# A decoder kernel in which strided cross-attention projects keys and values head by head, self-attention fuses its weights the other way round, and VectorE adds one of two causal masks

### What is the reference?

```python
# step 1: self-attention, 16 heads of 16; the down (256x1024) and up (64x16) weights have nothing between them
q_lat = (x @ Wq_down).reshape(b, t, H, L); q_c = einsum('bthl,ld->bhtd', q_lat, Wq_up_c)   # k, v likewise
scores = where(causal, einsum('bhqd,bhkd->bhqk', q, k) * scale, -inf)
y = softmax(scores) @ v @ Wc
# step 2: strided cross-attention, 8 heads of 32, 361 context rows
Q, K, V = q @ Wq + bq, ctx @ Wk + bk, ctx @ Wv + bv
scores = where((src - head) % 8 != 0, -1e30, Q K^T / sqrt(32))     # head h sees rows h, h+8, ... alone
out = softmax(scores) @ V @ Wo + bo
# step 4: linear attention in 16 pairs of batches
```

### Which lines change?

In the setup of self-attention the two factors of L403 change places: `up` is stationary (32 columns), `down` moves (256 columns), and the result is the transposed weight, which is copied out and turned back by 12 transposes. The ten small loads of `up` become one, the loads of `down` have a semaphore each so that each fusion starts with its own, and the rows of batch 0 are loaded ahead of two of them. The mask of the first scores leaves TensorE; VectorE adds a table `later_keys` instead, from PSUM `A` to a new SBUF tile `masked`, and takes the maximum from there after the rotary products. The weights of later stages are loaded stage by stage over five periods.

```diff
+                for k, name in enumerate(("L0_attn_Wq_down", "L0_attn_Wk_down", "L0_attn_Wv_down")):
+                    sp.dma_start(down[:, k, :, :], w[name].rearrange("(h l) c -> l h c", l=P)).then_inc(down_in[k], 16)
...
+                def fuse(k):
+                    pe.wait_ge(down_in[k], 16)
+                    for h in range(HEADS // 2):
+                        m, g = divmod(h, 4)
+                        last = nc.tensor.matmul(A[32 * g:32 * g + 32, k, m * D:(m + 1) * D], up[:, k, :, :].rearrange("p two d -> p (two d)"),
+                                                down[:, k, h, :], start=True, stop=True)
...
-                    for h in range(HPG):
-                        nc.tensor.matmul(A[:T, h, 0:G * T].rearrange("p (j t) -> p j t", t=T), causal[:],
-                                         identb[:].unsqueeze(1).to_broadcast([T, G, T]), start=True, stop=False, skip_group_check=True)
...
-                        pe.wait_ge(max_ready, at(later(b, 1), 1, 1))
+                        pe.wait_ge(masked_ready, at(later(b, 1), 1, 1))
...
+                    nc.vector.tensor_tensor(masked[:].rearrange("p h (j t) -> p h j t", t=T), A[:T, :, 0:G * T].rearrange("p h (j t) -> p h j t", t=T),
+                                            later_keys[:].unsqueeze(1).unsqueeze(1).to_broadcast([T, HPG, G, T]), ALU.add).then_inc(masked_ready, 1)
```

```diff
-                        last = nc.tensor.matmul(K[g][:, 0:NH * KPH], wk[:, c, g * P:(g + 1) * P], ctxT[:, k, c, :, 0:KPH],
-                                                start=(c == 0), stop=(c == KC - 1))
+                    for g in range(KC):
+                        for c in range(KC):
+                            for lane in range(LANES):
+                                head = LANES * g + lane
+                                last = nc.tensor.matmul(KT[HD * lane:HD * (lane + 1), g * KPH:(g + 1) * KPH], wk[:, c, HD * head:HD * (head + 1)],
+                                                        ctxT[:, k, c, head, 0:KPH], start=(c == 0), stop=(c == KC - 1))
...
+                            for two in range(2):
+                                head = 2 * p + two
+                                o = KC * T + head * HD
+                                last = nc.tensor.matmul(QV[SLOT * two:SLOT * two + KPH, o:o + HD], ctxT[:, k, c, head, 0:KPH],
+                                                        wv[:, c, HD * head:HD * (head + 1)], start=(c == 0), stop=(c == KC - 1))
```

More of the change, by code:

```diff
@@ L380, in body @@
                         rows(later(b, 4))
-                    if b[1] < 0:
-                        for held in later_weights[b[1] - FIRST::-FIRST]:
-                            held.load(sp)
                     if has(-1):
                         residual(later(b, -1))
+                    if -1 <= b[1] < LOW:
+                        for held in later_weights[b[1] + 1]:
+                            held.load(sp)
                     if has(-3):
@@ L397, in _, with turn_fused @@
                     pe.sem_inc(sem, per * LEAD)
-                pe.wait_ge(w_in, W_ALL)
[L399 to L406, removed]
+                pe.wait_ge(up_in, 32)
+                def fuse(k):
[4 more added lines that the diff above has]
+                                                down[:, k, h, :], start=True, stop=True)
+                    last.then_inc(fused, 1)
+                def turn_fused(k):
+                    pe.wait_ge(turned_w_ready, k + 1)
+                    for c in range(KC):
+                        for m in range(KC):
+                            o = c * D + m * P
+                            last = nc.tensor.transpose(C[k][:, o:o + P], turned_w[:, k, m * D + c * P:m * D + (c + 1) * P], ident[:])
+                    last.then_inc(fused_turned, 1)
+                fuse(0)
+                fuse(1)
+                turn_fused(0)
+                fuse(2)
+                turn_fused(1)
+                turn_fused(2)
+                pe.wait_ge(w_in, W_ALL)
+                pe.wait_ge(fused_sb, 3)
                 pe.wait_ge(const_ready, 1)
@@ L733, in body @@
                     if has(1):
-                        maxima(later(b, 1))
+                        mask(later(b, 1))
                     if has(2):
                         rope(later(b, 2))
+                    if has(1):
+                        maxima(later(b, 1))
                     if has(-1):
@@ L958, in mix @@
                     pe.wait_ge(v_ready, at(b, 1, 1))
[L959 to L960 removed]
+                    pe.wait_ge(r_ready, at(later(b, -1), 1, 1))
                     for p in range(PAIRS):
[L962 removed]
+                        last = nc.tensor.matmul(AV[:T, p * PW:(p + 1) * PW], pT[:, p, :], v_bd[k][:, p, 0:PW], start=True, stop=True)
                     last.then_inc(av_done, 1)
@@ L975, in project_out @@
                     for c in range(KC):
-                        last = nc.tensor.matmul(S[:T, 1, 0:D], yT[:, c, :], wo[:, c, :], start=(c == 0), stop=(c == KC - 1))
+                        last = nc.tensor.matmul(AV[:T, D:2 * D], yT[:, c, :], wo[:, c, :], start=(c == 0), stop=(c == KC - 1))
                     last.then_inc(o_done, 1)
@@ L2348, in body @@
                         gain(later(b, -1))
-                        keep(later(b, -1))
                     if has(0):
@@ L2362, in body @@
                     if has(0):
+                        keep(b)
                         clip(b)
```

162 lines of the change are left out of this document (76 added, 86 removed).

### Where does the old version spend its time?

How to read it: one execution, slowest core, us unless ns; L and a number is a source line. 1 busy time by engine, 2 the same in 40 slices (tenths; PEclk the granted TensorE clock), 3 DMA queues, 4 the chain that set the end, 5 groups by cost and what they waited for, 6 DMA issues and landing times. The chain is left out here.

```text
span 2356.5 us, 58544 instructions
## 1 busy us (share of the span) xinstructions
PE 2059.4 (87%) x20310; PEld 1546.7 (66%) x20310; DVE 1374.0 (58%) x3422; ACT 1012.0 (43%) x2009; POOL 931.9 (40%) x978
## 2 busy tenths in 40 slices
PE   6999997999979894995799977999999999995666
PEld 4666665777768883774788865666766676663333
DVE  1344443455548774443455545677777777764998
ACT  0444442333321111442343433555555555542997
POOL 0111111111116774333554512566556655652343
PEclk9999998999989996997798987999999999996555
DMA  6110101555532213993433301111011011000111
GB/s 200 52 31 26 31 28 46 203 206 205 205 107 61 53 50 111 300 288 111 118 99 90 84 26 43 33 35 31 27 35 35 25 32 35 27 12 20 52 58 45
DMA packets 157645, 192.77 MB, mean 82 GB/s; under 512 B 28517, under 2 KB 141160, under 8 KB 157559
## 3 DMA queue, kind: packets, MB, share of 16 engines
q1 hardware_dynamic: 147287, 189.03, 25.6%
q0 software_dynamic: 10272, 2.62, 0.6%
HBM read 140.74 MB, written 77.51 MB: 93 GB/s over the span
## 5 line engine op out<-in xcount | busy, mean ns | idle before, releaser
L2944 DVE TENSOR_REDUCE xa_kq<-xa_A 100x4 f32<-100x1444 f32 x128 | 212.6, 1661 | 157.8 <-PE xa_A L2613 157.8
L2847 POOL TENSOR_TENSOR xa_prob<-xa_prob,xa_exp_bias 121x1600 f32<-121x1600 f32 x64 | 228.9, 3576 | 41.1 <-ACT xa_prob L2772 41.1
L2772 ACT ACTIVATE xa_prob<-xa_A 121x1600 f32<-121x1600 f32 x96 | 144.5, 1505 | 233.9 <-PE xa_A L2640 233.9
L1409 POOL DMA_INDIRECT slot_rows<-rt_x_again,rt_slot_u x150 | 155.2, 1035 | 66.4 <-issue 60.3
L2640 PEld LDWEIGHTS xa_A<-xa_q2T,xa_kqT 17*121 17x121 f32 x3072 | 92.3, 184 | 46.7 <-issue 29.5
L696 DVE TENSOR_REDUCE sa_kq<-sa_A 100x16 f32<-100x1600 f32 x32 | 58.4, 1826 | 105.0 <-PE sa_A L457 105.0
L2613 PE MATMUL xa_A<-xa_kqT 16*100 16x361 f32 x1024 | 112.4, 508 | 6.8 <-ACT xa_prob L2772 6.8
L654 POOL TENSOR_TENSOR sa_kq<-sa_rot_c,sa_rot_s 100x128 f32<-100x128 f32 x32 | 16.6, 518 | 245.0 <-DVE sa_rot_s L689 245.0
L2872 POOL TENSOR_TENSOR xa_o_rstd<-xa_o_var,xa_power 100x1 f32<-100x1 f32 x32 | 17.8, 557 | 240.1 <-DVE xa_o_var L2984 240.1
L2640 PE MATMUL xa_A<-xa_q2T,xa_kqT 17*121 17x100 f32 x3072 | 108.5, 278 | 4.8 <-DVE xa_kq L2944 4.2
L1655 POOL DMA_INDIRECT contrib<-ex_y,ex_place_u x64 | 62.4, 975 | 119.3 <-ACT ex_y L1707 106.8
(11 more groups left out here) (353 smaller groups left out, 5319.4 us busy)
## 6 DMA issues: line engine op xcount, KB each, us to landing
ex_w<-in_w13T SPq DMA_DIRECT2D x64, 352.0 KB
contrib<-xs_zero SPq DMA_DIRECT2D x30, 640.0 KB
la_rows<-contrib SPq DMA_DIRECT2D x16, 1200.0 KB
xs_ctxT<-in_ctxT SPq DMA_DIRECT2D x32, 512.0 KB
xa_rows_t<-in_ctx SPq DMA_DIRECT2D x96, 121.0 KB
ex_w<-in_w2T SPq DMA_DIRECT2D x64, 176.0 KB
slot_rows<-xs_zero SPq DMA_DIRECT2D x32, 272.0 KB
ex_x_t<-slot_rows SPq DMA_DIRECT2D x64, 136.0 KB, 6.0
```

Of the source, the lines that this page charges most:

```text
L1409: nc.gpsimd.indirect_dma_start(slot_rows, bass.IndirectOffsetOnAxis(slot_u[:, k, n:n + 1], 0), x_again[:, k, :], None, bounds_check=SLOTS ...
L2772: nc.scalar.activation(prob[:, n, :].rearrange("p (h a) -> p h a", h=HPG), A[:ROWS, :, 0:G * T], ACT.Exp, scale=EXP_SCALE).then_inc(exp_re ...
L2847: nc.gpsimd.tensor_tensor(chunk, chunk, exp_bias[:, n, :].unsqueeze(1).to_broadcast([ROWS, HEADS, T]), ALU.mult).then_inc(biased, 1)
L2944: nc.vector.tensor_reduce(kq[:T, k, NCH, 4 * j:4 * j + 4, DH:DH + 1].rearrange("p h o -> p (h o)"), A[:T, :, 0:src_len], axis=AXIS_X, op=A ...
```

### What were the times without the change?

| | |
|---|---|
| median of 3 runs | 2366.11 us (2358.11 to 2367.19) |
| profiled execution, its span | 2358.36 us, 2356.5 us |
| TensorE busy | 2059.4 us, 87% |
| VectorE, ScalarE, GpSimd busy | 58%, 43%, 40% |
| self-attention | about 0 to 398 us |
| strided cross-attention | about 400 to 692 us |
| linear attention | about 1100 to 1350 us |

### Faster or slower?

Change in run time: -6.4%.

| | before | after |
|---|---|---|
| median | 2366.18 us of 10 runs (2347.84 to 2373.64) | 2211.77 us of 10 runs (2203.4 to 2215.6) |
| profiled execution, its span | 2358.36 us, 2356.5 us | 2216.04 us, 2214.1 us |
| VectorE busy | 58% | 65% |

The ratio is 0.9356, 95% interval 0.9329 to 0.9384: 154 us less by the medians and 142.4 us by the spans, where I had forecast 126. Of the 22 us the spans hold 16 (142.4 against 126); the rest is that the profiled execution after is 4 us slower than its median and that I had added 2 us.

A forecast was written before the change was run, and what follows sets the result against it. TensorE was taken to bound the self-attention and strided loops; gains of 21 (setup), 26 (mask), 74 (strided) and 5 us (linear attention) sum to 126, from 2358.4 to 2232 us, given as 2234; range for 8 in 10: 2208 to 2268.

The forecast's parts named there:

- Bound: Self-attention and strided cross-attention loops: TensorE busy at least 95%, so work leaving its order shortens the period.
- Setup: Start of self-attention: loop begins at 17.6 us instead of 39.2, last fusion 1.8 us; gain 21 us, bounds 16 and 23.
- Mask: Self-attention: four matmuls a batch (0.81 us) leave TensorE, VectorE's addition takes 1.83 us; gain 26 us, bounds 14 and 29.
- Keys and values: Strided cross-attention, per period: keys 0.82 us instead of 2.55, values 1.28 us instead of 1.80.
- Change of shape: Strided cross-attention: three more steps between whole array and groups a period, 0.1 us each, 0.3 us, bounds 0 and 0.45.
- Other chains: Strided cross-attention: chains through ScalarE and VectorE have some 0.2 us slack at 6.2 us and bound below 5.7 us.
- Rival (b): Small matmuls all run at the 26 ns floor and chains bound at 5.7 us: 2215 us; chance 0.17.
- Queue (c): Strided cross-attention: table clearing and context fill the DMA queue, period stays 8.5 us: 2306 us; chance 0.05.
- Clock (d): Strided loop: TensorE's clock stays at 1.2 GHz, period's work 12.4 us: slower, 2430 us; chance 0.03.
- Linear attention: Key-value product moves into TensorE's first wait, `keep` moves to idle VectorE; 0.4 us a period, gain 5 us, bounds 0 and 8.

### Why the prediction came out as it did

**Bound.** Right: both loops were TensorE's, and what left its order shortened them.

**Setup.** 21 us forecast, 20.4 us by the loop's start and 22.7 us by exchange with the mask undone. The four groups at once, 1.8 us a fusion, measured 1.93. The 2.3 us between the two figures had no term: from the loop's start to its first weighted values are 30.2 us before and 27.6 us with the new setup and the old mask. Most of that is records at half speed, which last longer before. Eight transposes of `kq` still took 1.54 us at 58.66 us before, and 0.85 us at 35.85 us there. For this early part only durations tell the clock: its column reads 1.00 over the fusion, where a record took 0.215 us, twice the 0.112 us of the earlier trace rows.

**Mask.** 26 us forecast, 26.5 us by undoing it. The addition from PSUM took 1.82 us for 1.83, and the wait behind it is under 0.1 us.

**Keys and values.** Here the sum failed, in size. Keys: 26 ns a record forecast, 14.4 measured; the row that I took the price from has the same 32 stationary columns but 100 moving ones, so its 26 ns are about a quarter of what 100 columns cost, and 46 columns cost less than half of that. Values: 40 ns forecast, 25.6 measured. The 40 ns are what a record costs alone (42.5 in the run that orders them by halves). The term left out that two halves run at once, though the setup's term had used just that for four groups. Together 0.82 us a period, 26 us over 32 periods.

Of the Trainium skill's rule (TensorEngine Tiling, Instruction Overhead, 60 cycles for each matmul) the prediction said that it would make the values 0.8 us. They took 0.82, but not for that reason. The run in two orders shows that this is no fixed price: the same records cost 42.5 or 25.6 ns, and the keys 32 or 14.4. Nor do the 26 ns of the earlier trace rows bear it out, as the prediction said: those records move 100 columns each and go four at a time.

**Change of shape.** 0.3 us forecast for three more steps. By the starts, turned rows cost 0.06 us more than before, turned probabilities 0.09, the output projection 0.07 and the product with the values 0.05: 0.27 us. So 8.52 - 0.36 - 2.09 - 0.98 + 0.27 = 5.36 us, and 5.30 and 5.38 were measured. Over 32 periods that is 102 us; the stage gained 97.4, and its start at half clock takes the difference.

**Other chains.** "Below 5.7 us these chains bound" was wrong: at 5.3 us TensorE has no idle time. Rival (b) had the values' price right, the keys' nearly twice too high, and this floor wrong. That its total of 143 us fits the 142.4 measured is luck: its 90 us for the stage are 7 too few, and its 5 us for linear attention, with 3 us lost in the stages it put at nothing, are 9 too many.

**Queue (c).** Its demand was there, 0.94 of the DMA engines, and bound nothing; moving 0.9 MB a batch out of the stage changed no period.

**Clock (d).** It is no case of the whole loop, but it is real at its start: 19 us at half clock, 5 to 6 us lost. The sum had no term for it. Before the change the stage opened with 5 us of wide keys, and the clock was back when they ended.

**Linear attention.** 5 us forecast, nothing found. The product's move is worth 0.1 to 0.2 us a period, where I had 0.4. Part of the wait for the denominators' weights is left: in a period of the changed kernel the moved product starts at 1173.26 us and the denominators at 1173.83, 0.57 us later, where the next such product takes 0.31. The copy's move takes away TensorE's wait for the normalisation, which is 0.2 us a period with neither edit and 0.33 to 0.53 us with the products alone moved; the kernel with the products alone moved took 19 us more than the one with both. It also put the copy beside GpSimd's additions, where it takes 2.1 us instead of 0.7; VectorE's idle time hides that.

**What stays open.** Why a stretch at half clock falls in one linear-attention period and not in the next is not settled; most such stretches cost about 3 us and the longer ones 4.5 to 5 us, and their number goes along with much of the scatter: linear attention took 302.6 us with one within its loop, 310.3 and 310.7 with three and 317.6 with four. In the setup, the new order of the factors and the new order of the loads were not tried apart.

### What carries over to other kernels?

Price a small matmul by its columns, and then by what its neighbours do. At full clock a float32 record alone took about 0.87 ns for each stationary or each moving column, whichever were more: 40 ns (32 stationary, 46 moving), 43 ns (46 and 32), 111 ns (128 and 64). Neighbours that write different groups of partitions took that time together (four with 32 stationary and 100 moving columns 86 ns, by the single starts in the weighted values of self-attention), so order the records so that they do, and divide. Cutting a wide product down to the heads that are needed pays here although it doubles the matmuls, since with 128 stationary columns a record cost 109 ns though only 64 were moved through. Two edits that look separate can be one: try each without the other before either is called free.

### What did the runs show of the hardware?

- Small fp32 matmuls at full clock, by start to start: 14.4 ns a record (32 stationary, 46 moving columns, four groups in turn), 32 ns group by group, and in single starts 40 ns for four in turn or for one alone; 25.6 ns (46 stationary, 32 moving, two halves in turn), 42.5 ns half by half, and in single starts 43 ns for two in turn or for one alone; 109 ns with 128 stationary and 64 moving.
- After some 11 us without work TensorE ran at half clock for 19 us of narrow matmuls, but for little more than 5 us when three wide products (six records of 512 columns) came first, after 7 us without work. With the small matmuls group by group it was 13 us, with the wide values 24 us.
- VectorE's addition of two SBUF tensors, 512 elements, took 681 to 693 ns by itself and up to 3347 ns beside GpSimd's additions, and one of GpSimd's own went from 1.27 us to 1.49 us in the mean and 1.61 at most.
- DMA engines busy 0.94 of the time at 331 GB/s left TensorE without idle time in the strided loop.
